# Feed-forward results dealt out in quarters, two early table loads, two unread products, and a moved loop jump

**Profiler page.** One profiled execution on the slowest core, in us unless ns is written; L12 is line 12 of the kernel. 1 busy time (PEld: TensorE's weight loads), 2 busy tenths in 40 slices (PEclk: granted clock), 3 DMA queues, 4 the chain that ended last, 5 costly groups with the idle time before them and its releaser, 6 DMA issues.

```text
span 6993.1 us, 119693 instructions
## 1 busy us (share of the span) xinstructions
PE 6472.8 (93%) x35616; PEld 3555.5 (51%) x35616; DVE 4884.8 (70%) x9803; ACT 3678.2 (53%) x4903; POOL 1219.2 (17%) x1826
## 2 busy tenths in 40 slices
PE   6899999999999999999999999999999999999998
PEld 5355373553736536364363644636446374553734
DVE  4867668576685766857678586785867758677585
ACT  3453735537455474544646446464464645647455
POOL 1013021130211203012030120302203022130212
PEclk9899999999999999999999999999999999999999
DMA  1302011020110201102011020110301103011020
GB/s 46 50 8 43 17 31 30 8 46 18 31 26 8 46 18 31 26 8 51 13 31 26 8 51 13 31 26 8 56 8 31 26 8 56 8 31 29 16 44 7
DMA packets 144384, 187.36 MB, mean 27 GB/s; under 512 B 32736, under 2 KB 76768, under 8 KB 143712
## 3 DMA queue, kind: packets, MB, share of 16 engines
q1 hardware_dynamic: 143712, 179.00, 13.8%
HBM read 124.38 MB, written 50.33 MB: 25 GB/s over the span
## 4 chain that ended last, share of the span: by engine, by line
PE 55%; issue 21%; DVE 12%; POOL 7%; ACT 2%; DVEq 1%; SPq 1%; DMA 0%; POOLq 0%; ACTq 0%
PE banks L1179 15%; PE bank L1393 10%; PE bank L1361 9%; DVE neg L1090 5%; PE banks L1381 5%; PE banks L1425 4%; PE bank L1179 3%; PE bank L1292 3%; DVE neg L1082 2%; POOL r L739 2%; PE banks L1190 2%; PE bank L1290 1%; ACT r L859 1%; POOL ln_s L722 1%; PE bank L1190 1%
## 5 line engine op out<-in xcount | busy, mean ns | idle before, releaser
L859 ACT ACTIVATE r<-banks 128x1024 f32<-128x1024 f32 x2048 | 2002.4, 1024 | 560.4 <-PE banks L1381 558.6
L1090 DVE TENSOR_REDUCE neg<-bank 128x1 f32<-128x512 f32 x2560 | 1646.7, 685 | 471.6 <-PE bank L1361 468.1
L1393 PE MATMUL bank<-r,v_aug 128*32 128x512 f32 x8192 | 1108.3, 615 | 10.1 <-ACT r L859 10.1
L1082 DVE TENSOR_REDUCE neg<-bank 128x1 f32<-128x1024 f32 x768 | 919.4, 1219 | 147.9 <-PE bank L1361 141.0
L720 POOL TENSOR_TENSOR ln_s<-ln_s,cols 128x1 f32<-128x1 f32 x512 | 131.1, 256 | 3821.5 <-DVE ln_s L956 3821.5
L1425 PE MATMUL banks<-w_f,r 128*128 128x256 f32 x2048 | 566.3, 403 | 24.2 <-DVE r L1137 16.0
L1412 PE MATMUL banks<-r_a,w_f 128*128 128x512 f32 x1024 | 539.4, 636 | 33.7 <-DVE r L1137 33.3
L1425 PEld LDWEIGHTS banks<-w_f,r 128*128 128x128 f32 x2048 | 351.4, 189 | 180.1 <-issue 99.8
L739 POOL TENSOR_TENSOR r<-r 128x512 f32<-128x512 f32 x256 | 326.1, 1274 | 517.7 <-DVE r L1128 517.1
L714 POOL TENSOR_TENSOR r<-r 128x256 f32<-128x256 f32 x256 | 198.0, 773 | 1131.3 <-DVE r L1027 1131.3
L814 ACT ACTIVATE r<-banks 128x512 f32<-128x512 f32 x128 | 76.1, 595 | 502.3 <-PE banks L1190 502.3
(11 more groups left out here) (171 smaller groups left out, 11502.9 us busy)
## 6 DMA issues: line engine op xcount, KB each, us to landing
q_scratch<-q_parts SPq DMA_DIRECT2D x64, 512.0 KB, 4.3
q_first<-q_scratch SPq DMA_DIRECT2D x192, 128.0 KB, 4.5
q_second<-q_scratch SPq DMA_DIRECT2D x192, 128.0 KB, 6.1
q_own<-q_scratch SPq DMA_DIRECT2D x192, 128.0 KB, 7.8
q_late<-q_scratch SPq DMA_DIRECT2D x192, 128.0 KB, 6.3
xs<-x SPq DMA_DIRECT2D x64, 256.0 KB, 2.8
out<-xf SPq DMA_DIRECT2D x32, 512.0 KB, 3.0
w_f<-W SPq DMA_DIRECT2D x2, 1024.0 KB, 9.2
```

The source lines that it names most:

```text
L859: a(probs[:, 4 * (c % 2) + h, :], ps03[:, lo:lo + 2, :].rearrange("p a n -> p (a n)"), ACT.Exp, scale=1.0 / HD ** 0.5).then_inc(S["p"], 1)
L1082: last = v.tensor_reduce(neg[:, u % 2, n:n + 1], ps47[:, lo:lo + 2, :].rearrange("p a n -> p (a n)"), AX.X, ALU.max, negate=True).then_inc ...
L1090: v.tensor_reduce(neg2[:, n, r:r + 1], src, AX.X, ALU.max, negate=True).then_inc(S["mx"], 1)
L1393: last = mm(bank[7][32 * h:32 * h + 32, :], v_aug[:, TT * r + c, u % KV, :], probs[:, 4 * (c % 2) + h, r * HALF:(r + 1) * HALF], start=(c ...
```

**Old kernel.**

- time, median of 3 runs: 6996.9 us (6988.78 to 6999.5)
- profiled execution, its own time: 6994.8 us
- span of the profile: 6993.1 us
- mean granted TensorE clock: 0.983
- PE busy: 6472.8 us (93%)
- DVE busy: 4884.8 us (70%)
- ACT busy: 3678.2 us (53%)
- POOL busy: 1219.2 us (17%)
- PE, share of the chain that ended last: 55%; issue 21%; DVE 12%; POOL 7%

**Task.**

```python
x = L0_attn_x                                    # (16, 1024, 256)
x = _layernorm(x + _L0_attn_ref(x, ...))         # linear attention with decay, 8 heads of 64, gated
x = _layernorm(x + _L0_ffn_ref(x, ...))          # mix with the previous token, sigmoid gate, squared relu
x = _layernorm(x + _L1_attn_ref(x, ...))         # softmax attention, 16 query heads, 4 key heads of 16
x = _layernorm(x + _L1_ffn_ref(x, ...))          # below

def _quantum_transform(hidden, theta, w_real, w_imag):
    imag = w_imag * jnp.sin(theta + hidden * 0.1)
    quantum_phase = jnp.cos(theta) * w_real + jnp.sin(theta) * w_imag
    return hidden + quantum_phase * imag * 0.1
hidden = x @ W1 + b1                             # 256 -> 1024
act = jax.nn.relu(_quantum_transform(hidden, ...))
out = act @ W2 + b2                              # 1024 -> 256
```

**Patch.** The change has five parts. The first three results of the first half are no longer put whole behind the hidden blocks 3, 5 and 7 of the second half, but in quarters behind blocks 2 to 6; the fourth follows the last block, and the last rounding moves from behind the first quarter of the third result to behind the first quarter of the fourth. ScalarE runs a one-column Sin behind the last value projection and a one-column Exp behind the second result of the second half; nothing reads them, and they load the tables there. In the first attention step TensorE multiplies two unread products into bank 7 where the `av` would stand. TensorE's loop is cut behind the second score product of the first attention step instead of at the end of the turn; VectorE's loop is already cut elsewhere. The first turn's rest is then run by a loop body's code.

```diff
--- before.py
+++ after.py
@@ -28,6 +28,7 @@
 SLOTS = 6
 WIDE = 3
 MX_START = 2
+RESULT_PARTS = (0, 0, 2, 2, 2, 2, 4, 0)
 KROWS = 3 * HD
 KSTACK = KROWS + 2
 LN_EPS = 1e-5
@@ -167,15 +168,13 @@
             piece()
             if (u, c) == (0, 0):
                 o.extend([("nb", 2, 7), ("out", 1)])
-            if last[0] >= 0:
-                o.append(("av", *last, 0))
+            o.append(("av", *last, 0) if last[0] >= 0 else ("idle", "av", 1))
             o.append(("s", u, c, 2))
             piece()
             o.append(("s", u, c, 3))
-            if last[0] >= 0:
-                o.append(("av", *last, 1))
-                if c == 0:
-                    o.append(("ot", u - 1))
+            o.append(("av", *last, 1) if last[0] >= 0 else ("idle", "av", 1))
+            if c == 0 and u:
+                o.append(("ot", u - 1))
             piece()
     o.extend([("av", NU - 1, TT - 1, 0), ("av", NU - 1, TT - 1, 1), ("ot", NU - 1), ("idle", "ot", 1), ("tr", NU - 1)])
     o.append(("idle", "dv", 1))
@@ -215,12 +214,15 @@
 
     for f in range(NF):
         o.extend(hidden(0, f))
+    rest = [key for t in range(TT - 1) for key in result(0, t)]
     for f in range(NF):
         o.extend(hidden(1, f))
-        if f in (3, 5, 7):
-            o.extend(result(0, (f - 3) // 2))
-    o[-4:-4] = [("hd", 2 * NF - 1)]
-    o.extend(result(0, 3))
+        for _ in range(RESULT_PARTS[f]):
+            o.append(rest.pop(0))
+            if o[-1][0] == "nb":
+                o.append(rest.pop(0))
+    o.extend(result(0, TT - 1))
+    o.insert(o.index(("w20", 0, TT - 1)) + 1, ("hd", 2 * NF - 1))
     o[-2:-2] = [("hb",)]
     for t in range(TT):
         o.extend(result(1, t))
@@ -841,6 +843,9 @@
                         _, h, m = key
                         (src,) = full(act, b, key)
                         a(q_parts[:, 0, m, h * HALF:(h + 1) * HALF], src, ACT.Identity, bias=bq[:, m:m + 1]).then_inc(S["part1"], 1)
+                    elif key in (("pv", 1), ("w2", 1, 1)):
+
+                        a(cols[:, 60:61], minus_half, ACT.Sin if k == "pv" else ACT.Exp)
                     elif k == "pk":
                         g = key[1]
                         (src,) = full(act, b, key)
@@ -1192,8 +1197,8 @@
 
             pe.wait_ge(c_pool, 14)
             pe.wait_ge(c_dve, N_C_DVE)
-            def turn(b):
-                for key in orders[b.part]:
+            def turn(b, keys):
+                for key in keys:
                     k = key[0]
                     if k == "xt":
                         _, h, kd = key
@@ -1224,8 +1229,10 @@
                         flip(key, [attn[:, h * TT + t, kd * P:(kd + 1) * P] for t in range(TT)])
                     elif k == "idle":
 
+                        if key[1] == "av":
+                            take(pe, b, ("ot", 0))
                         for _ in range(key[2]):
-                            mm(bank[3], ident[:], w_f2[:, 0:2, :].rearrange("p a n -> p (a n)"), start=True, stop=True)
+                            mm(bank[7 if key[1] == "av" else 3], ident[:], w_f2[:, 0:2, :].rearrange("p a n -> p (a n)"), start=True, stop=True)
                     elif k in ("g", "v"):
                         _, h, t = key
                         take(pe, b, key)
@@ -1427,10 +1434,18 @@
                         if k == "w2":
                             last.then_inc(fills(whole), 1)
 
-            turn(Turn(0, "first"))
+            def until(keys):
+
+                i = keys.index(("s", 0, 0, 1)) + 1
+                return keys[:i], keys[i:]
+
+            head, tail = until(order)
+            turn(Turn(0, "first"), until(orders["first"])[0])
             with pe.Fori(1, NB) as i:
-                turn(Turn(i, "loop"))
-            turn(Turn(NB, "last"))
+                turn(Turn(i - 1, "loop"), tail)
+                turn(Turn(i, "loop"), head)
+            turn(Turn(NB - 1, "loop"), tail)
+            turn(Turn(NB, "last"), orders["last"])
 
 
 INPUTS = {
```

**Predicted.** TensorE and VectorE were taken to pace feed-forward, TensorE and ScalarE attention. Per turn -2.1 + 0.8 + 0.9 - 1.5 - 0.6 - 1.2 = -3.7 us, times fifteen about -55 us, hence 6942, shaded to 6948 us, range 6912 to 6984.

**Effect.** The kernel now needs 1.3% more time.

The changed kernel took 7084.05 us (median of 4 runs, 7068.76 to 7089.03) against 6992.84 us; the ratio is 1.0127, with a 95% interval of 1.0113 to 1.0142. That is 91 us more, about 6 us for each of the 15 turns of the loop. The prediction was 6948 us, 45 us faster.

A forecast was written before the change was run, and what follows sets the result against it.

The forecast's parts named there:

- The removed pause: TensorE's 2.26 us "issue" pause at the turn's border: everything behind it waits, so removing it gains about 2.1 us a turn.
- 0.8 us were left: The pause returns behind attention's second score pair, where TensorE already waits 0.56 and 0.87 us; about 0.8 us a turn remains.
- strongest way to slower: Attention's moved pause keeps the clock low, products cost 1.9 us, quarters lose 1.0; +1.5 us a turn, about 7020 us; slower 0.06.
- a gain of 1.2 us a turn: Feed-forward, second half's hidden blocks: quarters shrink the 1.58 and 0.83 us waits for VectorE, net 1.2 us gained a turn.
- The thinner end behind the last hidden block: Feed-forward: less matmul work left to hide the last block's sine and relu; in the slower case 1.0 us lost.
- The unread products: First attention step: two added products cost 0.9 us a turn, from four such matmuls taking 1.88 us.
- 1.5 us of gain in the sum: First 10 us of attention, granted clock 0.68: full speed saves roughly 3 us, half counted for the new pause, 1.5 us.
- The early tables: Before attention's first exponential: hoisting the 1.28 us table load gains 0.6 us a turn, as the next scores come behind the jump.
- The sine table's load: Already ends 0.90 us before the sine's input arrives from GpSimd, so loading it early gains nothing.

**Why the prediction was wrong.**

**The main cause is the moved loop jump.** With everything of the change but the jump the kernel took 6990.7 us, the same as before (6992.8 us); with the jump 7084.1 us. The jump back costs TensorE a pause at whatever place it stands. Three steps of the argument about it failed.

**The removed pause was worth 0.5 us a turn, not 2.1.** The prediction held that everything behind the 2.26 us pause at the turn's border waits for it. Only TensorE's transposes did. The first query product also needs x_low_part, which VectorE makes when it has normed the last output tiles, and VectorE was busy with these norms during the pause; in the kernel before it stood still for only 0.45 us between the last norm and x_low_part. With the pause gone the transposes start earlier and the query product waits 2.0 us for x_low_part: 29.9 us over 15 turns, where the pause had taken 28.8 us in 14. The border shrank from 66.2 to 65.7 us. Most of this is the clock: in 4 of the 14 turns with the old pause the clock fell to its lower level behind it, and the border took 67.2 us; in the other ten it took 65.8 us, 0.1 us more than in the changed kernel. The row with "issue" named what stood directly in front of the transposes; the next product's inputs, in VectorE's timeline, had to be read too.

**The pause is 3.7 us at the new place, not the 2.26 us of the old one.** The prediction took its length over unchanged and took 1.4 us of waits off, so 0.8 us were left. The profile shows pauses of 3.48 to 4.00 us there against 1.83 to 2.39 us at the border, and in the 14 turns with the pause the time from the first score product to the next maxima grew from 1.37 to 4.60 us, 3.2 us a turn.

The DMA records of the same traces show where the difference comes from. At every one of the 14 pauses, in both kernels, a transfer of 16,384 bytes starts within 1 us of the pause's beginning, on the queue that the page of the profile calls "q8 instruction". At the border it starts 0.85 us *before* the last matmul in front of the jump ends; in attention it starts 0.66 us *after* it. From its start to the next matmul it takes nearly the same time at both places: 2.9 us (2.7 to 3.3) at the border and 3.1 us (2.8 to 3.4) in attention. So of the 1.7 us that the new pause is longer, 1.5 us are issued work that no longer covers the transfer. The longer the transfer (0.9 to 1.5 us), the longer the wait behind its start: the matmul comes 1.6 to 2.0 us after its end in every turn. That TensorE waits there for its own instructions is read from these times; the records do not name the engine. In front of the jump stand 16 matmuls (3.71 us) in a row at the border and four (0.85 us) in attention; why the transfer does not start even earlier behind the 16 stays open. The Trainium skill, "Advanced Engine Details and Errata", section "Engine Queue Depths", gives TensorE a queue of 64 instructions; no run here shows the queue's depth. The section "Control Flow Timing" of the same page gives a branch 51 to 108 ns; the pause at this loop's jump is 1.8 to 4.0 us, and here the measurement decides.

**The pause takes away what the products and the tables give.** The products are two multiplications in the first attention step that nobody reads; the tables are the exponential's and the sine's, loaded early. The jump costs 40 us alone but 93 us beside them. The prediction's strongest way to slower had named this mechanism, at a chance of 6%, but sized it far too small. Alone, the two unread products cut the time at the lower clock from 7.7 to 0.7 us a turn and made the kernel 15 us faster. With the jump in front of them they come behind a 3.7 us pause and run at the lower level, 2.07 us for the first of them in 14 turns and for the second in 9 of these, and the low time is 7.3 us again. In numbers: in these 14 turns it takes 7.8 us from the first maxima to the first product with the values, and 5.3 us with everything but the jump, 2.5 us more. With the 3.2 us of the pause that is 5.7 us, of which the shorter border (66.5 to 65.7 us) gives 0.8 us back. A mean turn is 5.3 us longer in the profile (436.4 against 431.0 us); the times say 6.2 us (93 us over 15). The profiled execution of the changed kernel was its fastest, at 7068.8 us and a mean granted clock of 0.985; the other three took 7081 to 7089 us at 0.982 or 0.983. So the missing microsecond goes with more time at the lower level; where in the turn it lay, no kept trace shows.

**The quarters were a loss of 30 us, not a gain of 1.2 us a turn.** The change deals the first half's results out behind the hidden blocks of the second half in quarters instead of whole. The prediction took the waits in front of hidden blocks (1.58 us) and results (0.83 us) as a fault of the order that a finer deal would mend. The finer deal removed the ones in front of hidden blocks (33.3 to 1.2 us) and put 1.58 us twice in front of results instead, because each of the last two results takes a bank that VectorE must first read for a hidden block, and VectorE had little time to spare: in 45 us of the second half's hidden blocks it was busy for 41.1 us already before. In the old order the last result took the bank of an earlier result and did not wait. The thinner end behind the last hidden block, which the prediction did name, showed as a wait for the last relu of 1.12 us instead of 0.50 us. The sum of the waits went up by 1.5 us a turn; alone the quarters measured 7024.4 us.

**The unread products were priced at half their work.** The prediction took the four instructions of 1.88 us at the border for four products, but a product is two instructions, so the two new products take 1.88 us as well, not 0.9 us. It did not matter where the clock stayed up: alone they were worth 15 us, 1.0 us a turn, against 0.9 us of cost and 1.5 us of gain in the sum, since they stand in waits that were there anyway (from the first maxima to the first product with the values it took 5.4 us before and 5.6 us with the products alone).

**What held.** With the jump in its old place the unread products hold the clock. The early tables were worth 10 us alone, 0.65 us a turn, as counted (0.6). The sine table's load gave nothing to see: in both traces the first sine starts after GpSimd, not after the load.

The three parts without the jump thus add to +30 - 15 - 10 = +5 us, and measured together they gave -2 us, with an interval of 10 us less to 3 us more.

**What to carry to other kernels.**

A pause with the cause "issue" in front of an engine's next instruction is only worth removing if that engine's *next dependent* work has its inputs: read the other engines' timelines over the same microseconds, and take the difference to the input that comes last. A loop's jump should stand where the engine has a long run of issued work in front of it and another engine is the late one behind it, so that the pause is covered from both sides; in front of a stage where the clock is already in danger it costs its own length and the clock too. Parts of a change that act on the same few microseconds are to be tried with and without each other: here the products were a gain, and beside the jump none.

**What was not expected of the hardware.**

The same loop jump pauses TensorE for 1.83 to 2.39 us at one place of the program and for 3.48 to 4.00 us at another, although the time from the start of its 16,384 byte instruction transfer to the next matmul is 2.9 and 3.1 us. Four matmul instructions, 1.9 us of work, decided the clock at attention's beginning: with them alone added, the granted clock stayed at 1.00 in 14 of 16 turns, and without them 7 to 8 us of each turn ran at 1.2 GHz. And a stop of about 2 us at the border was followed by a drop of the clock to its lower level in some turns and not in others: the pause in front of the transposes in 4 of 14 turns of the kernel before, the wait behind them in 3 of 15 turns of the changed kernel, in 6 with the jump alone and in 12 without the products, 1.3 to 1.5 us lost each time. What decides between them no run here shows.
